# Last node phase of a graph network: the order of ScalarE's copies, gates and root in a round

## The edit

In every round but the last ScalarE now copies all six chunks of the coming round first, and then makes the gates and the root of the round that was just mapped. The instructions are the same, and no other engine's program changes.

```diff
-                def turned_out(i, parts):
-                    for c in parts:
+                def turned_out(i):
+                    for c in range(PARTS):
                         act.wait_ge(q("turned_pe"), PARTS * i + c + 1)
                         for p, cols in turned(banks, WIDTH[c], c % 2 * 2):
                             last = s.activation(turnedT[0:WIDTH[c], c, cols], p, ACT.Copy)
...
-                turned_out(0, range(PARTS))
+                turned_out(0)
                 with act.Fori(0, NODE_ITERS - 1) as i:
+                    turned_out(i + 1)
                     exponent(i)
-                    turned_out(i + 1, range(5))
                     root(i)
-                    turned_out(i + 1, range(5, PARTS))
                 exponent(NODE_ITERS - 1)
                 root(NODE_ITERS - 1)
```

## The computation

```python
o_s = agg_s @ lin2_ws * a * _inv(S_MID)
o_v = jnp.einsum('nci,cd->ndi', agg_v, lin2_wv) * a[:, :, None] * _inv(V_MID)
pre_s = sc_s + o_s          # sc_s, sc_v: the node's features through sc_ws, sc_wv
pre_v = sc_v + o_v
scalars = jax.nn.silu(pre_s[:, :64])
gates = jax.nn.sigmoid(pre_s[:, 64:96])
gated = gates[:, :, None] * pre_v
out = jnp.concatenate([scalars, gated.reshape(n, 3 * V_OUT)], axis=-1)
...
x = _layernorm(x + out, axis=-1)
```

## Baseline

| | before |
|---|---|
| median of 3 runs | 10977.98 us |
| profiled execution: its own time | 10981.44 us |
| profiled execution: span | 10979.5 us |
| mean granted TensorE clock | 0.896 of full speed |
| busy, whole span | PE 78%, DVE 74%, POOL 58%, ACT 55% |

### Profiler output for the unedited kernel

One profiled execution on the slowest core, in us unless ns is written; L12 is line 12 of the kernel. 1 busy time (PEld: TensorE's weight loads), 2 busy tenths in 40 slices (PEclk: granted clock), 3 DMA queues, 4 the chain that ended last, 5 costly groups with the idle time before them and its releaser, 6 DMA issues. The chain is left out here.

```text
span 10979.5 us, 200239 instructions
## 1 busy us (share of the span) xinstructions
PE 8545.6 (78%) x51550; PEld 6929.4 (63%) x51550; DVE 8088.0 (74%) x20449; ACT 6023.4 (55%) x14705; POOL 6395.0 (58%) x5659
## 2 busy tenths in 40 slices
PE   5788888888888888853777666688888888888866
PEld 3566666666666666643776555566666666666666
DVE  5788887777777777777777555677777777777744
ACT  2677777777777777750000122466666666666642
POOL 0777777777777777754888200355555555555520
PEclk7899999999999999986888766799999999999988
DMA  3333333333333333333555201344444444444443
GB/s 100 92 105 105 105 105 105 103 104 104 105 105 105 104 105 105 104 108 120 172 175 174 65 27 40 90 150 149 150 148 149 149 151 146 150 150 149 148 124 103
DMA packets 1025297, 1303.00 MB, mean 119 GB/s; under 512 B 356442, under 2 KB 662016, under 8 KB 1024516
## 3 DMA queue, kind: packets, MB, share of 16 engines
q1 hardware_dynamic: 773636, 838.93, 24.0%
q0 software_dynamic: 251136, 459.61, 16.9%
HBM read 830.83 MB, written 467.10 MB: 118 GB/s over the span
## 5 line engine op out<-in xcount | busy, mean ns | idle before, releaser
L1690 POOL DMA_INDIRECT conv_src<-conv_table,conv_pair x1872 | 1919.4, 1025 | 1638.3 <-DVE conv_prod L1853 1068.5
L1781 ACT ACTIVATE conv_scaled<-conv_onehot,conv_pair 128x128 f32<-128x128 f32 x5592 | 1659.2, 387 | 1153.9 <-DVE conv_onehot L1819 1115.2
L669 POOL DMA_INDIRECT att_dstg<-dst_table,att_rec x1680 | 1808.1, 1076 | 512.2 <-issue 508.0
L669 POOL DMA_INDIRECT att_srcg<-src_table,att_rec x1680 | 1757.8, 1046 | 529.6 <-issue 501.8
L728 PE MATMUL att_banks<-att_ident,att_ch 128*128 128x128 f32 (+1 forms) x5004 | 721.1, 281 | 756.7 <-ACT att_chT L817 756.7
L728 PEld LDWEIGHTS att_banks<-att_ident,att_ch 128*128 128x128 f32 (+1 forms) x5004 | 558.1, 139 | 967.0 <-ACT att_chT L817 855.5
L1723 PE MATMUL conv_banks<-conv_w_last,conv_hid 64*128 64x224 f32 x1858 | 627.3, 419 | 568.7 <-DVE conv_prod L1853 567.5
L1736 PE MATMUL conv_banks<-conv_prod,conv_onehot 128*128 128x192 f32 x3712 | 1057.6, 368 | 0.0
L1183 PE MATMUL attend_banks<-attend_wm,attend_onehot 128*128 128x168 f32 x4160 | 756.3, 351 | 367.0 <-POOL attend_wm L1164 220.2
L741 PE MATMUL att_banks<-att_w_b,att_chT 128*128 128x224 f32 x3328 | 1022.5, 390 | 0.0
L1183 PEld LDWEIGHTS attend_banks<-attend_wm,attend_onehot 128*128 128x128 f32 x4160 | 730.4, 225 | 392.8 <-issue 236.1
(11 more groups left out here) (340 smaller groups left out, 21549.1 us busy)
## 6 DMA issues: line engine op xcount, KB each, us to landing
agg<-conv_acc SPq DMA_DIRECT2D x928, 288.0 KB, 2.3
attend_msg<-messages SPq DMA_DIRECT2D x520, 320.0 KB, 3.0
messages<-att_msg SPq DMA_DIRECT2D x416, 320.0 KB
conv_pair<-in_conv_rec SPq DMA_DIRECT2D x944, 70.0 KB
att_es<-in_att_es SPq DMA_DIRECT2D x212, 256.0 KB
conv_src<-conv_table,conv_pair POOLq DMA_INDIRECT x1872
out_row<-agg SPq DMA_DIRECT2D x14, 2016.0 KB, 10.1
att_srcg<-src_table,att_rec POOLq DMA_INDIRECT x1680
```

What stands on the lines that cost most here:

```text
L669: g.indirect_dma_start(out=rows[slot][:, u, :], out_offset=None, in_=table[:, :], in_offset=bass.IndirectOffsetOnAxis(ap=rec[q][:, UNIT * ...
L1690: g.indirect_dma_start(out=src[q][:, u, 0, :], out_offset=None, in_=x_table[:, :], in_offset=bass.IndirectOffsetOnAxis(ap=ends[q][:, u // ...
L1781: last = s.activation(scaled[h][:, u, d, :], onehot[h][:, u, :], ACT.Copy, scale=geo[q][:, u // 2, u % 2, PLANE_AT[d]:PLANE_AT[d] + 1])
```

## On the chip

The edit cost 0.55% of the run time.

The changed kernel is slower. Its median is 11043.81 us (11021.45 to 11063.2, 8 runs), against 10983.55 us for the kernel before (10975.92 to 10996.61, 8 runs): the ratio is 1.0055, with a 95% interval of 1.0044 to 1.0066. The profiled execution took 11060.32 us with a span of 11058.5 us.

What follows compares the result with a forecast made beforehand. Bound: last-phase round edges without overlap, 27.6 us a round. Copies 6.9 plus maps 11.8 make 18.7 us, 8.9 less; thirteen edges give 116 us, less 1 us end lag: 10863 us, range 10852 to 10893.

Steps and rivals of the forecast that it cites:

- The copies straight behind the turning let the maps start 6.9 us after the last ones.: Last phase, round edges: first copy about 0.7 us after the maps end, six copies about 6.2 us, then maps.
- The gates begin 4.8 us later, and the chain to the output, 12.8 us, lies beside the next maps.: Last-phase rounds: gates start 4.8 us later, but the 12.8 us from gates to output multiply overlaps the next maps.
- The output ends a little behind the maps, and this lag stays off the loop, since the next gates are needed only after six more copies.: Last-phase rounds: output chain ends at about 19.7 us, a little behind the maps, without lengthening the 18.7 us round.
- TensorE's clock holds and the maps take 11.8 us.: TensorE in the last phase: without long idle time the clock is 2.4 GHz, with maps of 11.77 us against 13.43.
- The strongest way to the other side: the clock stays at 1.2 GHz throughout, about 11059 us.: TensorE, last phase: shorter waits keep 1.2 GHz; copies 10.3, maps 23.5, round 33.8 us; slower by over 0.2%: chance 0.03.

## Afterwards

### Why the prediction was wrong

The prediction was 10863 us, and the kernel took 11043.81 us, 60 us more than before instead of about 115 us less. In what follows, "turning" is TensorE's transposing of a round's rows, "maps" are the 84 matmuls behind it, and the "output" is VectorE's last multiply of a round. The main cause is one release that the prediction never looked at: the buffer of a round's rows is loaded again only when that round's output has been made. Moving the gates behind six copies delays the output until 0.9 us after the maps have ended, which is after the moment at which TensorE wants the next rows. TensorE then waits 12.7 us for the 2 MB load, in each of 12 rounds, 152.8 us in all, and turns more slowly behind it. Such a round takes 33.2 us instead of 18.7 us, which is more than the 9.0 us that the new order saves (27.7 to 18.7 us). With the order kept as changed and only this release taken away, by letting VectorE read the features from buffers of its own and issuing the load ahead of the output's store, the kernel took 10881.72 us. That is a ratio of 0.9906 to the kernel before (0.9885 to 0.9926), about the 0.9895 that was forecast.

Point by point:

- *The copies straight behind the turning let the maps start 6.9 us after the last ones.* Right, where the rows are there. The first round of the changed kernel, whose successor was loaded ahead, took 18.68 us against 18.7 us forecast, and with the load freed all thirteen did.
- *The gates begin 4.8 us later, and the chain to the output, 12.8 us, lies beside the next maps.* Right: the chain took 13.0 us in the trace.
- *The output ends a little behind the maps, and this lag stays off the loop, since the next gates are needed only after six more copies.* This is the step that failed. It asked only when the output's engine is needed again. The output also releases SyncE's store and both loads for the round after next. In the kernel before this load was issued 1.9 us after the maps began and had 11.4 us until it was needed, 1.3 us more than the 10.1 us to its landing. A slack of 1.3 us cannot take a delay of 4.8 us together with maps and turning that are shorter. The changed order has the load issued after the maps have ended, with nothing left to cover it. The terms at hand give the size: the output was forecast to end 19.7 us after the last maps' end, and in the trace of the kernel before 1.4 us pass from there to the issue of the load and 10.1 us to its landing. That makes 31.2 us, while the next turning wants the rows at 18.7 us: an estimate of 12.5 us of waiting, against 12.7 us measured.
- *TensorE's clock holds and the maps take 11.8 us.* Right for the maps, which take 11.76 us in every round against 13.43 us before. Before, TensorE stood idle for 2.85 us just ahead of them, and the clock fell in their first 4 us (the row below this list). Now 1.06 us of idle time stand there, and the clock reads 1.00 over the maps. For the turning the step was not right. In the changed kernel's new wait the clock fell, and it read 0.50, the 1.2 GHz level, for the first 3.5 us of the turning. Turning and copies took 8.9 us and not 6.9 us, a consequence of the load and not a cause of its own: with the load freed the clock reads 1.00 there.
- *The strongest way to the other side: the clock stays at 1.2 GHz throughout, about 11059 us.* The time is close by luck, with a round of 33.8 us forecast and 33.2 us measured; the mechanism is another. The maps never ran at 1.2 GHz. The rival that should have been named is the load.

The kernel before, first 4 us of a round's maps: stretch, length, busy us of PE, PEld, DVE, ACT and POOL with their instructions, granted clock, DMA share, GB/s.

```profile
10864.50:10868.50 4.00, 3.96 (x14) 3.96 (x15) 0.57 (x2) 0.00 (x0) 0.00 (x0) 0.57 0.56 143
```

The loop that binds has changed its shape. Before, it was maps, gates, norm, root and last copy in series: 27.7 us. Now the load for round i+2 comes behind the output of round i, and the gates of round i+1 come behind the copies of round i+2, hence behind that load. So load, turning, copies, gates and norm are passed once in every round: 33.2 us, with the maps free beside them. Three further runs bear this out. With 72 of 576 columns of sums loaded, the load was 4.5 us shorter and the round 4.55 us shorter (28.63 us). With the gates put back in front of the copies and all six copies left ahead of the root, the load still binds, but the next gates no longer stand behind it, so that the chain takes two rounds: 23.5 us each, 10931.29 us in all, a ratio of 0.9942. The half of the change that only moves the sixth copy is thus a gain by itself. And with the load freed in the old order no gain came (1.0012, interval 0.9999 to 1.0024; 27.8 us a round), for there it was not in the loop.

The Trainium skill, page "Perfetto Trace Analysis", section "Optimization Strategy", says that the same gap repeating on the engine that should be saturated can mean that there is not enough SBUF or PSUM for the next tile, and names the buffer count. This case's trace agrees: TensorE's wait of 12.7 us comes back in 12 rounds, and two extra buffers of 4.5 KB a partition (7 blocks of 160 values of 4 bytes), with the load issued earlier, remove it.

### What to carry to other kernels

Before an engine's work is put later because "its result is needed late", list everything that this result releases, the buffer's next load first, and compare each with its slack in the trace; a load that lands 1.3 us before its use shows in no wait and is still the next bound. When work is reordered within a round, write the loops anew, each with the number of rounds that it spans: here one move put the gates behind a load and turned a load with a whole round of maps over it into one that every round waits for. The sign that the order was good and only a release was late was in the changed kernel's own first round, 18.7 us against 33.2 us.

### What the runs showed of the hardware

Turning alone brought TensorE's clock up. The windows of the kernel before, just ahead of its first maps, and of the changed kernel, behind a wait for the load, hold no other matmul than the transposes. Each row has the stretch, its length, the busy us of PE, PEld, DVE, ACT and POOL with their instructions, the granted clock, the DMA share and GB/s. The kernel before:

```profile
10580.00:10584.80 4.80, 4.76 (x23) 4.71 (x24) 0.02 (x1) 1.97 (x5) 0.00 (x0) 0.50 0.00 0
10584.80:10588.80 4.00, 2.81 (x21) 2.14 (x19) 0.00 (x0) 3.82 (x8) 0.00 (x0) 0.97 0.01 4
```

The changed kernel:

```profile
10817.50:10821.00 3.50, 3.50 (x17) 3.46 (x18) 0.00 (x0) 1.22 (x3) 0.00 (x0) 0.50 0.00 0
10821.00:10824.00 3.00, 3.00 (x19) 2.77 (x18) 0.00 (x0) 2.28 (x6) 0.00 (x0) 0.68 0.00 0
10824.00:10826.50 2.50, 1.27 (x11) 0.81 (x8) 0.00 (x0) 2.31 (x7) 0.00 (x0) 1.00 0.00 0
```

In both the granted clock rises from 0.50 to 0.97 or 1.00 while TensorE only transposes, and so the maps behind them start at 2.4 GHz. The Trainium skill, page "TensorE: Matmul & The Clock Gate", Part 4 on the transpose, says, beside its times for bf16 transposes, that the full clock does not engage for transpose mode. These float32 transposes differ, and the measurement decides.

The clock then held through turning with short gaps. With the load freed TensorE was busy 5.26 us of the 7.00 us of turning, and the clock read 1.00:

```profile
10757.00:10764.00 7.00, 5.26 (x44) 4.33 (x42) 2.79 (x6) 5.62 (x13) 0.00 (x0) 1.00 0.71 199
```

The same window has loads running at 199 GB/s beside the turning, and the round stayed at 18.68 us, as in the changed kernel's first round, whose turning had no load beside it. So the extra 560 KB a round and the overlap cost the round nothing that can be seen.
